# Query product by input chunks, value products between the turns, and the residual through PE

### Which function is being tuned?

```python
def _gqa_forward(hidden_state, encoder_hidden_state, encoder_attention_mask, Wq, bq, Wk, bk, Wv, bv, Wo, bo, gamma, beta):
    q = hidden_state @ Wq + bq
    k = encoder_hidden_state @ Wk + bk
    v = encoder_hidden_state @ Wv + bv
    ...
    scores = jnp.einsum('bkgld,bksd->bkgls', q, k) * scale
    scores = scores + encoder_attention_mask[:, :, None, :, :]
    attn = jax.nn.softmax(scores, axis=-1)
    out = jnp.einsum('bkgls,bksd->bkgld', attn, v)
    ...
    out = out @ Wo + bo
    x = out + hidden_state
    mu = jnp.mean(x, axis=-1, keepdims=True)
    var = jnp.var(x, axis=-1, keepdims=True)
    return (x - mu) * jax.lax.rsqrt(var + EPS) * gamma + beta
```

### Which lines change?

The query product goes over the input chunks in pairs: both column halves of chunks 0 and 1, then half 0 of chunks 2 and 3; its high passes wait for the high part of the input alone. GpSimd's last bias row stands behind its copies and splits of the last weight block. The value product of the third pair of units is issued in three parts between the turns of unit 6, and which engine copies the turned tiles of unit 6 is dealt otherwise. The residual goes into the two PSUM halves of the output product through a product with the identity, the first half of the output product goes into the same two banks, and the norm reads them directly.

```diff
--- before.py
+++ after.py
@@ -90,7 +90,8 @@
 QH_ACT = [(c, jp) for c, jp in PICKED if c % 2 == 0]
 QH_DVE = [(c, jp) for c, jp in PICKED if c % 2]
 
-PT_ACT = [(u, t) for u in range(len(UNITS)) for t in range(NT) if t == 0 or t == 2 and u % 4 == 3]
+PT_ACT = [(u, t) for u in range(len(UNITS)) for t in range(NT)
+          if t == 0 and u != LAST - 1 or t == 2 and (u % 4 == 3 or u == LAST - 1)]
 PT_DVE = [(u, t) for u in range(len(UNITS)) for t in range(NT) if (u, t) not in PT_ACT]
 
 
@@ -364,7 +365,7 @@
 
             sp.wait_ge(bo_add, 2)
             sp.dma_start(gb, gb_d.partition_broadcast(S)).then_inc(gb_loaded, 16)
-            sp.wait_ge(fin, 2)
+            sp.wait_ge(fin, 3)
             sp.dma_start(out_d[:, 0:D // 2], x_sb[:, 0:D // 2]).then_inc(out_stored, 16)
             sp.wait_ge(out_stored, 32)
 
@@ -468,9 +469,6 @@
                 other = slice((1 - a) * 4 * HS, (2 - a) * 4 * HS)
                 pool.wait_ge(pads, 5 + a)
                 pool.memset(f32(kh_all[other, :, a, 1:T1]), 0.0).then_inc(pads, 1)
-            pool.wait_ge(pads, 7)
-            add_bias_row(3)
-
             b = BLOCK["LO", 0]
             pool.wait_ge(fc2_mm, 2)
             for c in range(4):
@@ -481,6 +479,7 @@
                 hi, lo, full = weight_parts(("LO", 0), c)
                 pool.wait_ge(last_hi, c + 1)
                 pool.tensor_tensor(lo, full, f32(hi), ALU.subtract).then_inc(w_lo_pool, 1)
+            add_bias_row(3)
             for jp in range(2):
                 js = slice(2 * jp, 2 * jp + 2)
                 pool.wait_ge(z1_inv, jp + 1)
@@ -839,7 +838,7 @@
             load_table(0, ACT.Sqrt)
             act.wait_ge(ln_step, LN_STEPS * 3 + 3)
             act.activation(rstd[:, 1:2], rstd[:, 0:1], ACT.Sqrt).then_inc(root, 1)
-            act.wait_ge(fin, 3)
+            act.wait_ge(fin, 4)
             act.dma_start(out_d[:, D // 2:D], x_sb[:, D // 2:D]).then_inc(out_stored, 16)
 
 
@@ -1178,19 +1177,21 @@
                     mm = pe.transpose(q1_ps[half][:, c % 2 * S:(c % 2 + 1) * S], x_sb[:, c * P:(c + 1) * P], ident[0:S, 0:S])
                 mm.then_inc(ht_mm, 1)
 
-            def queries1(half, part=range(C)):
+            def queries1(half, part):
 
                 cols = slice(half * D // 2, (half + 1) * D // 2)
+                if half == 0 and part[0] == 0:
+                    pe.wait_ge(proj_out, NUMBER["Q1", 0, 0])
+                pe.wait_ge(hb_hi, 2 * (LAYERS + 1) + part[0] // 2 + 1)
                 for c in part:
-                    if half == 0:
-                        if c == 0:
-                            pe.wait_ge(proj_out, NUMBER["Q1", 0, 0])
-                        if c % 2 == 0:
-                            pe.wait_ge(hb_lo, 2 * (LAYERS + 1) + c // 2 + 1)
-                        wait_low(pe, ("LQ", 0), c)
-                    for k, (a, b) in enumerate(PASSES):
-                        mm = pe.matmul(q1_out[half][0:S, 0:D // 2], hb_s[:, a, c, :], weights(("LQ", 0), b)[:, c, cols],
-                                       start=(c + k == 0), stop=(c == C - 1 and k == 2))
+                    wait_low(pe, ("LQ", 0), c)
+                    for b in range(2):
+                        pe.matmul(q1_out[half][0:S, 0:D // 2], hb_s[:, 0, c, :], weights(("LQ", 0), b)[:, c, cols],
+                                  start=(c + b == 0), stop=False)
+                pe.wait_ge(hb_lo, 2 * (LAYERS + 1) + part[0] // 2 + 1)
+                for c in part:
+                    mm = pe.matmul(q1_out[half][0:S, 0:D // 2], hb_s[:, 1, c, :], weights(("LQ", 0), 0)[:, c, cols],
+                                   start=False, stop=(c == C - 1))
                 if C - 1 in part:
                     mm.then_inc(proj_mm, 1)
 
@@ -1254,14 +1255,14 @@
                                       ident[0:S, 0:S])
                 mm.then_inc(t1_mm, 1)
 
-            def heads1_out(jp, a):
+            def heads1_out(jp, a, part=range(NT)):
 
                 if jp + a == 0:
                     pe.wait_ge(v1_out, NT)
                 if jp == 1 and a == 0:
                     pe.wait_ge(o_norm, 1)
                 first = 2 * (2 * jp + a)
-                for t in range(NT):
+                for t in part:
                     wait_probs(pe, first, t)
                     wait_probs(pe, first + 1, t)
                     rows = P if t < NT - 1 else T - (NT - 1) * P
@@ -1283,6 +1284,15 @@
                     mm = pe.transpose(z1_ps[jp][:, j % 2 * S:(j % 2 + 1) * S], q_sb[:, j * P:(j + 1) * P], ident[0:S, 0:S])
                 mm.then_inc(z_mm, 1)
 
+            def residual_in():
+
+                pe.wait_ge(y_add, GROUPS + 2)
+                pe.wait_ge(bo_add, 4)
+                pe.wait_ge(max1_done, J * len(UNITS))
+                for half in range(2):
+                    pe.matmul(y1_ps[half][0:S, 0:D // 2], ident[0:S, 0:S], x_sb[:, half * D // 2:(half + 1) * D // 2],
+                              start=True, stop=False)
+
             def out1_first():
 
                 for h in range(2):
@@ -1292,9 +1302,10 @@
                             pe.wait_ge(o_lo, 2 * GROUPS + 1)
                         if r:
                             wait_low(pe, ("LO", 0), h)
-                        mm = pe.matmul(t_ps[0:S, :], oT_s[:, l, h, :], weights(("LO", 0), r)[:, h, :],
-                                       start=(h + l + r == 0), stop=(h == 1 and l == 1))
-                mm.then_inc(y_mm, 1)
+                        for half in range(2):
+                            cols = slice(half * D // 2, (half + 1) * D // 2)
+                            pe.matmul(y1_ps[half][0:S, 0:D // 2], oT_s[:, l, h, :], weights(("LO", 0), r)[:, h, cols],
+                                      start=False, stop=False)
 
             def out1_last():
 
@@ -1310,7 +1321,7 @@
                         wait_low(pe, ("LO", 0), h)
                     cols = slice(half * D // 2, (half + 1) * D // 2)
                     mm = pe.matmul(y1_ps[half][0:S, 0:D // 2], oT_s[:, l, h, :], weights(("LO", 0), r)[:, h, cols],
-                                   start=(l + r == 0 and h == 2), stop=(l == 1 and h == 3))
+                                   start=False, stop=(l == 1 and h == 3))
                     if l == 1 and h == 3:
                         mm.then_inc(y_mm, 1)
 
@@ -1318,8 +1329,9 @@
             values1(1, range(0, 2))
             turn_x(1)
             values1(1, range(2, 4))
-            queries1(0)
+            queries1(0, range(0, 2))
             queries1(1, range(0, 2))
+            queries1(0, range(2, 4))
             queries1_turn(0)
             queries1(1, range(2, 4))
             pick_pair(0, 0)
@@ -1347,8 +1359,13 @@
                         probs1_turn(u, n)
                     if u == 4 and n == 1:
                         sums1_turn(0)
-                if u in (2, 4, LAST):
-                    heads1_out(*{2: (0, 0), 4: (0, 1), LAST: (1, 0)}[u])
+                    if u == LAST - 1 and n == 1:
+                        heads1_out(1, 0, range(0, 2))
+                if u in (2, 4):
+                    heads1_out(0, u // 2 - 1)
+                if u == LAST - 1:
+                    heads1_out(1, 0, range(2, 3))
+                    residual_in()
             sums1_turn(1)
             heads1_out(1, 1)
             out1_first()
@@ -1784,6 +1801,7 @@
             for u in range(len(UNITS)):
                 if u == LAST:
                     sums1_inverse(1)
+                    heads1_lo(0)
                 if u == 5:
                     heads1_norm(0)
                 if u + 2 <= LAST:
@@ -1795,36 +1813,28 @@
                 if u == 3:
                     sums1_inverse(0)
                 probs1_out(u, 2)
-                if u == 5:
-                    heads1_lo(0)
             heads1_norm(1)
             heads1_norm(2)
             heads1_lo(1)
             heads1_lo(2)
-            dve.wait_ge(y_mm, GROUPS + 1)
-            dve.wait_ge(bo_add, 4)
-            dve.wait_ge(y_add, GROUPS + 2)
-            dve.tensor_tensor(x_sb[:, :], x_sb[:, :], t_ps[0:S, :], ALU.add).then_inc(y_add, 1)
             for half in range(2):
-                cols = slice(half * D // 2, (half + 1) * D // 2)
-                dve.wait_ge(y_mm, GROUPS + half + 2)
-                if half == 0:
-                    dve.wait_ge(y_add, GROUPS + 3)
-                dve.tensor_tensor(x_sb[:, cols], x_sb[:, cols], y1_ps[half][0:S, 0:D // 2], ALU.add).then_inc(y_add, 1)
-                dve.wait_ge(y_add, GROUPS + half + 4)
-                dve.bn_stats(stats_halves[:, half, :], x_sb[:, cols]).then_inc(half_stats, 1)
+                dve.wait_ge(y_mm, GROUPS + half + 1)
+                dve.bn_stats(stats_halves[:, half, :], y1_ps[half][0:S, 0:D // 2]).then_inc(half_stats, 1)
             base = LN_STEPS * 3
             dve.wait_ge(half_stats, 2)
             dve.bn_aggr(mv[:, :], stats_halves[:, :, :]).then_inc(ln_step, 2)
             dve.wait_ge(ln_step, base + 2)
```

(7 more changed lines are left out.)

### What did one profiled run look like?

How to read it: one execution, slowest core, us unless ns; L and a number is a source line. 1 busy time by engine, 2 the same in 40 slices (tenths; PEclk the granted TensorE clock), 3 DMA queues, 4 the chain that set the end, 5 groups by cost and what they waited for, 6 DMA issues and landing times.

```text
span 323.7 us, 5417 instructions; the slowest of 8 cores (321.3 to 323.7 us)
## 1 busy us (share of the span) xinstructions
PE 303.5 (94%) x1830; PEld 263.9 (82%) x1830; DVE 245.1 (76%) x528; ACT 214.0 (66%) x497; POOL 132.5 (41%) x145
## 2 busy tenths in 40 slices
PE   2996999999999999999999999999999999899981
PEld 2983898899899889879988998998898789776751
DVE  1679778868586857887778685868768699789955
ACT  3474677767458757537667574577677599389951
POOL 0229947465086044125433660861246830180000
PEclk9999999999999999999999999999999999999997
DMA  7998684473533562432544634334627487430001
GB/s 194 273 266 207 232 265 144 152 254 130 158 132 131 179 241 81 180 130 84 207 145 143 246 140 165 131 131 149 259 67 285 150 231 193 75 113 0 2 2 29
DMA packets 13019, 50.95 MB, mean 157 GB/s; under 512 B 1688, under 2 KB 2152, under 8 KB 8656
## 3 DMA queue, kind: packets, MB, share of 16 engines
q1 hardware_dynamic: 12608, 50.46, 48.9%
q10 hardware_dynamic: 128, 0.11, 0.1%
q0 software_dynamic: 256, 0.03, 0.1%
HBM read 50.33 MB, written 0.23 MB: 156 GB/s over the span
## 4 chain that ended last, share of the span: by engine, by line
PE 79%; DVE 11%; ACT 4%; DMA 3%; issue 3%; SPq 0%; POOL 0%; DVEq 0%; ACTq 0%
PE bank L857 44%; PE bank L892 10%; PE bank L896 5%; PE bank L954 4%; PE bank L1087 4%; PE bank L936 3%; DMA p_all<-in_first 3%; DVE p_all L1735 2%; ACT p_all L789 2%; PE bank L956 2%; DVE w_split L1362 1%; PE bank L1120 1%; PE bank L916 1%; DVE w_raw L1742 1%; DVE hb_s L1362 1%
## 5 line engine op out<-in xcount | busy, mean ns | idle before, releaser
L419 POOL TENSOR_TENSOR w_split<-w_raw,w_split 128x512 fp32r<-128x512 f32 x68 | 89.3, 1341 | 36.3 <-ACT w_split L503 19.6
L503 ACT ACTIVATE w_split<-w_raw 128x512 fp32r<-128x512 f32 x164 | 91.2, 625 | 3.5 <-DMA w_raw<-in_w 3.3
L857 PE MATMUL bank<-ctx_s,w_split 128*128 128x376 f32 x384 | 73.9, 338 | 0.0
L857 PE MATMUL bank<-w_split,ctx_s 128*128 128x512 f32 (+1 forms) x288 | 71.0, 396 | 0.0
L1362 DVE TENSOR_TENSOR w_split<-w_raw,w_split 128x512 fp32r<-128x512 f32 x96 | 69.2, 761 | 0.4 <-ACT w_split L503 0.3
L857 PEld LDWEIGHTS bank<-ctx_s,w_split 128*128 128x128 f32 x384 | 65.3, 188 | 0.7
L857 PEld LDWEIGHTS bank<-w_split,ctx_s 128*128 128x128 f32 (+1 forms) x288 | 52.7, 186 | 11.5
L410 POOL DMA_DIRECT2D v_s<-vbias_s x8 | 4.6, 569 | 72.7 <-DVE v_s L1362 72.7
L892 PE MATMUL bank<-w_split,hb_s 128*112 128x512 f32 x96 | 27.9, 405 | 1.8 <-POOL w_split L419 1.7
L524 ACT ACTIVATE p_all<-bank,nmax 112x376 f32<-112x376 f32 x32 | 18.1, 570 | 16.9 <-DVE nmax L1383 16.9
L531 ACT ACTIVATE pT_s<-bank 128x336 fp32r<-128x336 f32 x32 | 14.4, 449 | 20.0 <-PE bank L936 19.9
(11 more groups left out here) (142 smaller groups left out, 513.2 us busy)
## 6 DMA issues: line engine op xcount, KB each, us to landing
w_raw<-in_w SPq DMA_DIRECT2D x33, 1024.0 KB, 6.1
w_raw<-in_w SPq DMA_DIRECT2D x36, 256.0 KB, 5.9
q_row<-in_qrow SPq DMA_DIRECT2D x9, 224.0 KB, 7.1
bo<-in_rows SPq DMA_DIRECT2D x1, 896.0 KB, 19.9
p_all<-in_first SPq DMA_DIRECT2D x2, 443.5 KB, 4.9
p_all<-in_first SPq DMA_DIRECT2D x1, 887.0 KB, 9.2
bo<-in_gb SPq DMA_DIRECT2D x1, 448.0 KB, 9.1
p_all<-in_pick SPq DMA_DIRECT2D x1, 264.0 KB, 6.2
```

The costliest lines, as they stand in the source:

```text
L419: pool.tensor_tensor(lo, full, f32(hi), ALU.subtract).then_inc(w_lo_pool, 1)
L503: act.activation(hi, full, ACT.Copy).then_inc(w_hi, 1)
L857: mm = pe.matmul(out, l(a), r(b), start=(i == 0 and k == 0), stop=(i == len(pairs) - 1 and k == len(PASSES) - 1))
```

### How fast was the old version?

| what | value |
|---|---|
| time, median of 3 runs | 325.54 us (324.51 to 326.29) |
| the profiled execution's own time | 325.53 us |
| its span on the slowest core | 323.7 us |
| spans of the 8 cores | 321.3 to 323.7 us |
| PE busy | 303.5 us (94%) |
| VectorE (DVE) busy | 245.1 us (76%) |
| ScalarE (ACT) busy | 214.0 us (66%) |
| GpSimd (POOL) busy | 132.5 us (41%) |
| mean of VectorE's split of 128x512 (L1362) | 761 ns |
| granted TensorE clock, die 0 and die 1 | 0.995 and 0.994 |

### Did it help?

Run time went down by 0.69%.

The changed kernel takes 323.4 us (median of 7 runs, 322.82 to 323.73) against 325.54 us: the ratio of its runs to those of before is 0.9931, with a 95% interval of 0.9911 to 0.9951. That is 2.1 us less by the medians.

What follows compares the result with a forecast made beforehand. The prediction took the last 50 us to be held by PE's waits and pauses and VectorE's closing additions. Savings of 0.4 + 0.4 + 0.7 = 1.5 us turn 325.54 into 324.0 us, range 322.9 to 325.3.

Steps and rivals of the forecast that it cites:

- Query product: Before the scores: without the bias row and the low-part wait, PE runs 18 matmuls back to back, saving 0.4 us.
- Value products and residual: Before unit 7's turns: pauses of 1.26 us hold the 1.34 us product, ScalarE's copy stops setting the start; 0.4 us net.
- End: After the output product: VectorE's additions of 0.43 and 0.33 us go, split centring costs 0.1 back; net 0.7 us.
- The way to the other side: At unit 7, pauses are no room: middle stretch costs 1.3 us, eating savings of 1.1; end 325.8 us; slower had 0.04.

### Why was the prediction right in its total and where it was not?

The forecast was 324.0 us with a range of 322.9 to 325.3; 323.4 us (ratio 0.9931, 0.9911 to 0.9951) lies in it. Faster by more than 0.5% had been given 0.46 and within 0.5% 0.50; the ratio is 0.69% below one, with the near end of its interval at 0.49%. The gain is 2.1 us by the medians, or 2.0 us in the stretch itself, where 1.5 us had been summed: 0.4 us in the query product, 0.4 us in the value products with the residual ahead of unit 7, 0.7 us at the end. Moments below are microseconds from PE's first turn (transpose) of x, right ahead of the query product, as means over the cores of one profile.

**The main cause.** Two moves carry the gain. The first takes GpSimd's addition of 112x512 away from VectorE's split. Beside that addition the split takes 1.75 us, without it 0.68 us; with the addition put back alone VectorE's last operation came 0.86 us later, and the ratio to the kernel before was 0.9972. In the old order of the query product the same move is worth 1.08 us. The second issues a value product of 1.27 us in PE's pauses before the turns: with the residual left to VectorE and the copies dealt as before, the output product starts at 35.30 us, where the kernel before, less the 0.76 us of its query product, would start it at 36.69: 1.39 us. VectorE's low part of the first heads was moved in that run too and no run tells its share. With the value product put back behind unit 7's turns (and the copies and that low part as before) the last operation came only 0.67 us later than in the changed kernel, since the identity products then filled the pause ahead of unit 7. The rest of the change returns a part: the sum of the two, 1.08 + 1.39 = 2.47 us, less the 0.32 us of the new query order and the 0.14 us of the identity products, is the 2.01 us that the stretch lost (these are differences of the same moments, so the sum closes by itself and is no further evidence).

**Query product, forecast 0.4, measured 0.76 us.** The step said that PE, rid of the wait for the low parts, would run its first 18 matmuls back to back. The waits were named rightly, but the term was mis-sized. It gave the 18 matmuls 0.16 us each, from a group of 12 whose 1.92 us held a wait of 0.2 us for weights and the end of the last matmul, which overlaps nothing. The wait is that of the weight load in the trace of the kernel before, for the low part of the last chunk:

```profile
280.71 1.10 PEld L1192 LDWEIGHTS bank<-w_split,hb_s 128*112 128x112 f32 x9 [0.21 <-DVE w_split L1362]
```

Back to back the 18 took 2.31 us from 277.71 to 280.02, 0.13 us each, 0.57 us less than the 2.88 us reckoned. The subtraction was off as well: 281.4 less 281.1 is 0.3 and not 0.4 us, and it set the end of the matmuls against the start of the bias addition, which comes 0.11 us behind it. Unrounded that leaves 0.19 us, and with the 0.57 us the measured 0.76. The step also credited the new order along with the bias row. With the order alone put back the first query half came 0.32 us earlier, at 3.78 instead of 4.10 us. The new order does run the 18 matmuls without the wait for the last low part, in 2.31 us against 2.71, but half 0 is then the last of the three groups, and PE stands 0.59 us while VectorE adds the bias. The row's cost was the contention; the order saves PE 0.40 us and takes away the work that had covered the addition.

**Value products and residual, forecast 0.4, measured 0.47 us.** The reasoning held: the product fits into pauses of 0.79 and 0.47 us, unit 7's turns are not held up by it (without the identity products they start at 32.54 us, where the kernel before less the query product's 0.76 gives 32.53), and the two identity products cost 0.9 to 1.0 us on PE (1.05 us in the chain; without them the output product started 0.91 us earlier). One part of the step was wrong. It took part of the gain from the copy of unit 6's first tile, which went from ScalarE to VectorE and so no longer sets the start of unit 7. With the copies dealt as before the last operation came at 41.87 instead of 41.88 us, and at 41.74 in both deals when the identity products were away too: in that last run ScalarE's copy ends 0.16 us before unit 7's turns start (308.16 against 308.32 us in the trace of one core), hidden by the last part of the value product.

**End, forecast 0.7, measured 0.76 us.** Two additions of 0.43 and 0.33 us are gone, the two statistics take 0.77 us back to back where they took 0.43 and 0.44, and the split centring gives 0.12 us back (the reciprocal starts 0.85 us behind the start of the step ahead of the centring, before 0.73). The step's net was right, but seen with its price on PE the residual through the identity is a loss: the tail is 0.78 us shorter, the output product starts 0.91 us later, and with VectorE adding the residual the last operation came 0.14 us earlier, at 41.74 us. It gains where the pause is free: with the value product behind unit 7's turns, the identity products are worth 0.6 us, since they then fill the pause that the value product fills in the changed kernel. The prediction had its price in one term and its saving in another, and so did not see that this piece by itself loses beside the value product.

**The way to the other side** was that the pauses are no room and the middle stretch costs 1.3 us. It did not happen: the stretch from the first masked maximum to the second turn of unit 6 was 23.28 us in both kernels, and the next one, up to the output product, became 0.47 us shorter, with PE busy 5.64 of 5.64 us where it had been 4.85 of 6.11. A part of it is there: unit 7's turns do come later, at 33.50 us against 33.29, behind the identity products; but the 1.27 us of the value product no longer stand behind them.

**Why the split grew beside the addition.** The split started 0.08 us behind GpSimd's addition and ended 0.55 us behind its end, at 279.76 against 279.21; GpSimd's addition took 1.28 us there and 1.28 us in its new place, so only the one that came second was drawn out. The Trainium skill, SBUF — State Buffer, section "Who interferes with whom", says that a VectorE instruction with two SBUF inputs contends with a GpSimd instruction that reads SBUF, and that the order of issue decides which of two is blocked. The trace agrees, with an added 1.07 us beside an addition of 1.28 us. The same section says that a VectorE instruction with at most one SBUF input does not contend, outside the modes that use both ports. The trace agrees here too: the masked maxima, which read one operand from PSUM and one from SBUF, kept their 0.54 us while GpSimd's splits and the moved bias row ran, and stage 2 its 23.28 us.

What the times by themselves cannot settle is the sign of the last 0.14 and 0.32 us: the intervals of the ratios are 0.3 to 0.5% wide, 1.0 to 1.7 us. That rests on the moments of one profile for each kernel. They agree within 0.04 us over its cores, and the first query half, which five of the kernels share unchanged, came at 4.10 us in all five.

### What carries over to other kernels?

Where a VectorE operation with both inputs in SBUF lies on the critical path, look for a GpSimd operation with SBUF inputs beside it and put that off, even into a fuller stretch, so long as VectorE reads PSUM there. Count the pauses before filling them: two pieces of work that each gain in a pause do not both gain in the same one, and the one whose inputs are ready for all pauses should have it. An order that runs a product without a wait can still end its urgent half later; keep matmuls of the other half behind it, to cover the copy that follows.

### What did the runs show of the hardware?

A matmul of 256 columns with the identity and x, both plain f32, is two instructions in the trace. Two such products, four instructions, take 1.05 us of the chain and put the output product off by 0.91 us: 0.45 to 0.52 us each, 3.5 to 4 times the 0.13 us of a matmul of 256 columns whose operands are rounded to fp32r. The Trainium skill, FP8 and Floating Point Precision, section "TensorE Precision Notes", says that true FP32 makes four passes through the array; the ratio here is near to that. Spread over 8 cores, the 43.89 us behind one fixed point varied by 0.04 us, so a difference of 0.1 us can be read inside a stretch; the times, which lay between 324.51 and 326.29 us for the kernel before, could not show it.
